# 32x32 block inverses on GpSimd: from the identity on, rows split over 128 partitions

## The edit

The scratch tensors get other layouts, and the inverse starts from the identity in a tile of its own (rows) instead of being made in place. The even rows of each block's inverse lie on partitions 0 to 63 and the odd rows on 64 to 127; each half has its own copy of the block (halves0, loaded twice). The elimination takes 31 columns instead of 30, with t//2+1 rows in each instead of t. The third of the stored columns that nothing reads is stored no more; stores and fetches are 8, 2, 1, 1, 6 and 8 instead of 4, 2, 2, 2, 3 and 4 for each head. The turned blocks are fetched ahead of the others, into t64 and tc2 with the columns in the order even, odd; ScalarE's copies of LA1, LA2 and LB1 follow this order.

```diff
--- before.py
+++ after.py
@@ -58,9 +58,9 @@
 
 def build(nc, x, w_heads, w_out, w_b, w_a, dt_bias, A_log, norm_w, router_w, w_up, w_down, out):
 
-    n_dram = nc.dram_tensor("n_scratch", (4, REP * B * 3, C32, C32), F32).ap()
-    r_dram = nc.dram_tensor("r_scratch", (4, 2 * REP * B, C32, C32), F32).ap()
-    rt_dram = nc.dram_tensor("rt_scratch", (4, 2 * REP * B, C32, C32), F32).ap()
+    n_dram = nc.dram_tensor("n_scratch", (4, 2, REP * B, C32, C32), F32).ap()
+    r_dram = nc.dram_tensor("r_scratch", (2, 4, 2 * REP * B, C32 // 2, C32), F32).ap()
+    rt_dram = nc.dram_tensor("rt_scratch", (2, 4, 2 * REP * B, C32, C32 // 2), F32).ap()
     eg_dram = nc.dram_tensor("eg_scratch", (HK, REP * B * EC), F32).ap()
 
     with ExitStack() as ctx:
@@ -673,9 +673,12 @@
             nm = [sb(f"nm{i}", [P, BH, 2, EC], F32, c3) for i in range(2)]
             halves = [sb(f"halves{i}", [P, NM * C64], F32, c3) for i in range(2)]
 
-            rb = halves[0][C64:P].rearrange("p (i c) -> p i c", c=C32)
-            prod = halves[1][C64:P, 0:256]
-            rbt = halves[1][C64:P].rearrange("p (i c) -> p i c", c=C32)
+            HR = C32 // 2
+            rows = sb("rows", [P, HR * C32 + 136], F32, c3)
+            nb = halves[0][:].rearrange("p (i c) -> p i c", c=C32)
+            rbt = halves[0][:, 0:C32 * HR].rearrange("p (c i) -> p c i", i=HR)
+            rb = rows[:, 0:HR * C32].rearrange("p (i c) -> p i c", c=C32)
+            prod = rows[:, HR * C32:]
             t64 = halves[1][0:C64].rearrange("p (m t) -> p m t", t=C64)
             rf = sb("rf", [P, NM, P], F32, c3)
             zz = sb("zz", [P, NM, P], F32, c3)
@@ -727,7 +730,7 @@
             acc_step = sem("acc_first_head", c3)
             init = sem("heads_init", c3)
             out_sem = sem("out_written", c3)
-            NELIM = 2 * (C32 - 2) + 2
+            NELIM = 2 * (C32 - 1) + 4
 
 
 
@@ -872,35 +875,34 @@
                     at_least(sp, nm_made, 16, n, 16)
                     for q in range(4):
                         first = C32 * q
-                        cols = nm[par][first:first + C32].rearrange("p m w e -> p (m w e)").rearrange("p (k s) -> p k s", s=S)
-                        sp.dma_start(n_dram[q].rearrange("k i x -> i k x"), cols[:, :, first:first + C32]
-                                     ).then_inc(blocks_out_sem, 16)
-                    at_least(sp, blocks_out_sem, 64, n, 64)
-                    at_least(sp, r_out, 32, n, 0)
-                    for c in range(2):
-                        sp.dma_start(rb[2 * NM * c:2 * NM * (c + 1)],
-                                     n_dram.rearrange("q (m k) i x -> k q m (i x)", k=3)[c]).then_inc(rb_in, 16)
+                        cols = nm[par][first:first + C32].rearrange("p m w e -> p (m w e)").rearrange("p (m k s) -> p k m s", k=3, s=S)
+                        for k in range(2):
+                            sp.dma_start(n_dram[q, k].rearrange("m i x -> i m x"), cols[:, k, :, first:first + C32]
+                                         ).then_inc(blocks_out_sem, 16)
+                    at_least(sp, blocks_out_sem, 128, n, 128)
+                    at_least(sp, rt_out, 16, n, 0)
+                    for h in range(2):
+                        sp.dma_start(halves[0][C64 * h:C64 * (h + 1)],
+                                     n_dram.rearrange("q k m i x -> (q k m) (i x)")).then_inc(rb_in, 16)
 
                 def blocks_back(n, it):
                     if isinstance(n, int) and n == 0:
                         sp.wait_ge(init, 3)
                     sp.wait_ge(elim, NELIM * n + NELIM - 1)
-                    for c in range(2):
-                        sp.dma_start(r_dram[:, c * BH:(c + 1) * BH].rearrange("q m i x -> q m (i x)"),
-                                     rb[2 * NM * c:2 * NM * (c + 1)]).then_inc(r_out, 16)
+                    sp.dma_start(r_dram.rearrange("h q m i x -> (h q m) (i x)"), rows[:, 0:HR * C32]).then_inc(r_out, 16)
                     sp.wait_ge(elim, NELIM * n + NELIM)
-                    for c in range(2):
-                        sp.dma_start(rt_dram[:, c * BH:(c + 1) * BH].rearrange("q m i x -> q m (i x)"),
-                                     rbt[2 * NM * c:2 * NM * (c + 1)]).then_inc(rt_out, 16)
-                    sp.wait_ge(r_out, 32 * n + 32)
+                    sp.dma_start(rt_dram.rearrange("h q m c i -> (h q m) (c i)"), halves[0][:, 0:C32 * HR]).then_inc(rt_out, 16)
+                    sp.wait_ge(rt_out, 16 * n + 16)
                     at_least(sp, a_full, 1, it.a_before("U2_1"), 0)
+                    for q, tile, step in ((0, t64[0:C32], C32), (1, t64[C32:C64, :, HR:], C32), (2, tc2[C64:C64 + C32], HR)):
+                        for h in range(2):
+                            sp.dma_start(tile[:, :, h * step:h * step + HR], rt_dram[h, q].rearrange("m c i -> c m i")
+                                         ).then_inc(turned_in, 16)
+                    sp.wait_ge(r_out, 16 * n + 16)
                     for q in range(4):
-                        rows = slice(C32 * q, C32 * (q + 1))
-                        src = r_dram[q].rearrange("m i c -> i m c")
-                        sp.dma_start(rf[rows, :, C32 * q:C32 * (q + 1)], src).then_inc(back_in, 16)
-                    sp.wait_ge(rt_out, 32 * n + 32)
-                    for q, tile in enumerate((t64[0:C32, :, 0:C32], t64[C32:C64, :, C32:C64], tc2[C64:C64 + C32])):
-                        sp.dma_start(tile, rt_dram[q].rearrange("m i c -> i m c")).then_inc(turned_in, 16)
+                        for h in range(2):
+                            sp.dma_start(rf[C32 * q + h:C32 * (q + 1):2, :, C32 * q:C32 * (q + 1)],
+                                         r_dram[h, q].rearrange("m i x -> i m x")).then_inc(back_in, 16)
 
                 load_decays(0)
                 sp.dma_start(wo[:], w_out[0]).then_inc(wo_in, 16)
@@ -943,23 +945,27 @@
 
                 def eliminate(n, it):
 
-                    gp.wait_ge(rb_in, 32 * n + 32)
-
                     if "W" in it.items:
                         gp.wait_ge(head_w_lo, 2 * n + 4)
-                    at_least(gp, rt_out, 32, n, 0)
-                    gp.memset(rb.rearrange("p i c -> p (i c)")[:, 0:C32 * C32:C32 + 1], 1.0).then_inc(elim, 1)
-                    count = 1
-                    for t in range(C32 - 2, 0, -1):
-                        w = C32 - 1 - t
-                        tmp = prod[:, 0:t * w].rearrange("p (i c) -> p i c", c=w)
-                        gp.wait_ge(elim, n * NELIM + count)
-                        gp.tensor_tensor(tmp, rb[:, 0:t, t:t + 1].to_broadcast([4 * NM, t, w]),
-                                         rb[:, t:t + 1, t + 1:].to_broadcast([4 * NM, t, w]), ALU.mult).then_inc(elim, 1)
-                        gp.wait_ge(elim, n * NELIM + count + 1)
-                        gp.tensor_tensor(rb[:, 0:t, t + 1:], rb[:, 0:t, t + 1:], tmp, ALU.add).then_inc(elim, 1)
+                    at_least(gp, elim, NELIM, n, 0)
+                    at_least(gp, r_out, 16, n, 0)
+                    first = n * NELIM
+                    gp.memset(rows[:, 0:HR * C32], 0.0).then_inc(elim, 1)
+                    gp.wait_ge(elim, first + 1)
+                    for h in range(2):
+                        gp.memset(rows[C64 * h:C64 * (h + 1), h:HR * C32:C32 + 2], 1.0).then_inc(elim, 1)
+                    count = 3
+                    gp.wait_ge(rb_in, 32 * n + 32)
+                    for t in range(C32 - 1):
+                        w, r = C32 - 1 - t, t // 2 + 1
+                        tmp = prod[:, 0:r * w].rearrange("p (i c) -> p i c", c=w)
+                        gp.wait_ge(elim, first + count)
+                        gp.tensor_tensor(tmp, rb[:, 0:r, t:t + 1].to_broadcast([P, r, w]),
+                                         nb[:, t:t + 1, t + 1:].to_broadcast([P, r, w]), ALU.mult).then_inc(elim, 1)
+                        gp.wait_ge(elim, first + count + 1)
+                        gp.tensor_tensor(rb[:, 0:r, t + 1:], rb[:, 0:r, t + 1:], tmp, ALU.add).then_inc(elim, 1)
                         count += 2
-                    gp.wait_ge(elim, n * NELIM + count)
+                    gp.wait_ge(elim, first + count)
                     gp.tensor_copy(rbt, rb.rearrange("p i c -> p c i")).then_inc(elim, 1)
 
                 gp.memset(rf[:], 0.0).then_inc(init, 1)
@@ -1046,13 +1052,16 @@
                         elif item == "LA1":
                             a.wait_ge(a_full, it.a(item))
                             bank = it.abank[item]
-                            a.copy(p1[C32:C64].rearrange("p m t -> p (m t)"), bank[C32:C64, :])
-                            a.copy(p1[C64 + C32:P].rearrange("p m t -> p (m t)"), bank[C64 + C32:P, :]).then_inc(a_free, 1)
+                            for end in (C64, P):
+                                ins = a.copy(p1[end - C32:end].rearrange("p m (i h) -> p m h i", h=2),
+                                             bank[end - C32:end].rearrange("p (m h i) -> p m h i", h=2, i=HR))
```

(14 more changed lines are left out.)

## The program it belongs to

```python
def step(St, inp):
    q_t, k_t, v_t, g_t, b_t = inp
    St = St * jnp.exp(g_t)[..., None, None]
    v_old = jnp.einsum('bhk,bhkv->bhv', k_t, St)
    delta = (v_t - v_old) * b_t[..., None]
    St = St + k_t[..., None] * delta[:, :, None, :]
    o = jnp.einsum('bhk,bhkv->bhv', q_t, St)
    return (St, o)
```

## Where the time went without the edit

| | before |
|---|---|
| median of three runs | 1287.56 us |
| the profiled execution: its own time, its span | 1299.38 us, 1297.6 us |
| mean granted TensorE clock | 0.93 |
| TensorE (PE) busy | 1114.2 us, 86% |
| VectorE (DVE) busy | 840.6 us, 65% |
| ScalarE (ACT) busy | 648.8 us, 50% |
| GpSimd (POOL) busy | 653.1 us, 50% |
| the elimination's products and sums, L957 and L960 | 249.8 and 262.8 us busy in 480 each, mean 520 and 547 ns |
| GpSimd idle ahead of the elimination, L951 | 273.0 us in 16 |

### One profiled run, no edit

How to read it: one execution, slowest core, us unless ns; L and a number is a source line. 1 busy time by engine, 2 the same in 40 slices (tenths; PEclk the granted TensorE clock), 3 DMA queues, 4 the chain that set the end, 5 groups by cost and what they waited for, 6 DMA issues and landing times.

```text
span 1297.6 us, 22128 instructions
## 1 busy us (share of the span) xinstructions
PE 1114.2 (86%) x8190; PEld 840.1 (65%) x8190; DVE 840.6 (65%) x1469; ACT 648.8 (50%) x1192; POOL 653.1 (50%) x1076
## 2 busy tenths in 40 slices
PE   4899999855898989899799979897998999698747
PEld 3676666523576776768486757676775768486636
DVE  5532222278776788587959776886879497758304
ACT  3321222144574657376556747573756476466412
POOL 2601000158384838574774758385838555682720
PEclk8989999987897999899989989997999899899959
DMA  9720110231313140413131331303140313212011
GB/s 326 319 96 24 42 45 21 94 103 68 67 59 100 37 127 8 128 32 103 35 99 36 98 84 50 101 33 102 53 113 24 110 32 103 45 64 42 19 31 41
DMA packets 140761, 101.06 MB, mean 78 GB/s; under 512 B 113904, under 2 KB 127856, under 8 KB 137328
## 3 DMA queue, kind: packets, MB, share of 16 engines
q1 hardware_dynamic: 139120, 95.45, 24.8%
q0 software_dynamic: 1536, 4.20, 0.9%
HBM read 75.57 MB, written 24.05 MB: 77 GB/s over the span
## 4 chain that ended last, share of the span: by engine, by line
PE 50%; DVE 23%; issue 5%; ACT 2%; DVEq 0%
DVE conv L1104 7%; DVE nm L1141 7%; PE rv L1369 6%; PE pj L1236 5%; PE ra L1336 5%; PE pj L1237 4%; PE pj L1238 4%; PE rv L1352 4%; DVE eg L1113 4%; PE ra L1326 3%; PE ra L1319 3%; PE rv L1344 2%; PE rv L1353 2%; PE pk L1277 2%; DVE acc L1210 2%
## 5 line engine op out<-in xcount | busy, mean ns | idle before, releaser
L1104 DVE SCALAR_TENSOR_TENSOR conv<-pj,taps,conv 128x510 f32<-128x510 f32 (+2 forms) x384 | 285.2, 744 | 93.3 <-ACT conv L997 82.8
L960 POOL TENSOR_TENSOR halves<-halves 64x30 f32<-64x30 f32 (+14 forms) x480 | 262.8, 547 | 37.6
L957 POOL TENSOR_TENSOR halves<-halves 64x30 f32<-64x30 f32 (+14 forms) x480 | 249.8, 520 | 37.6
L1236 PE MATMUL pj<-xhi,whi 128*128 128x512 f32 x384 | 184.1, 479 | 58.5 <-DVE conv L1104 55.4
L1238 PE MATMUL pj<-xhi,wlo 128*128 128x512 f32 x384 | 158.7, 413 | 0.0
L1237 PE MATMUL pj<-xlo,whi 128*128 128x512 f32 x384 | 158.6, 413 | 0.0
L1369 PE MATMUL rv<-wo,gated 128*128 128x256 f32 x512 | 152.7, 427 | 1.7 <-DVE acc L1210 1.4
L1141 DVE SCALAR_TENSOR_TENSOR nm<-pk,wneg,eg 128x512 f32<-128x512 f32 (+1 forms) x256 | 139.5, 606 | 14.5 <-PE pk L1280 14.4
L1236 PEld LDWEIGHTS pj<-xhi,whi 128*128 128x128 f32 x384 | 76.2, 198 | 111.7 <-DVE conv L1104 67.4
L997 ACT ACTIVATE conv<-pj,taps 128x512 f32<-128x512 f32 x128 | 87.6, 685 | 108.4 <-PE pj L1238 107.6
L951 POOL MEMSET halves<- 64x32 f32 x16 | 2.4, 152 | 273.0 <-DMA halves<-n_scratch 273.0
(11 more groups left out here) (197 smaller groups left out, 2210.8 us busy)
## 6 DMA issues: line engine op xcount, KB each, us to landing
eg<-eg_scratch SPq DMA_DIRECT2D x16, 1536.0 KB
wraw<-w_heads SPq DMA_DIRECT2D x16, 776.0 KB
w1a<-w_up SPq DMA_DIRECT2D x10, 1024.0 KB, 6.9
n_scratch<-nm SPq DMA_DIRECT2D x64, 96.0 KB, 2.8
w2a<-w_down SPq DMA_DIRECT2D x8, 512.0 KB
wo<-w_out SPq DMA_DIRECT2D x16, 256.0 KB
halves<-n_scratch SPq DMA_DIRECT2D x32, 128.0 KB, 2.5
r_scratch<-halves SPq DMA_DIRECT2D x32, 128.0 KB
```

What stands on the lines that cost most here:

```text
L957: gp.tensor_tensor(tmp, rb[:, 0:t, t:t + 1].to_broadcast([4 * NM, t, w]), rb[:, t:t + 1, t + 1:].to_broadcast([4 * NM, t, w]), ALU.mult).t ...
L960: gp.tensor_tensor(rb[:, 0:t, t + 1:], rb[:, 0:t, t + 1:], tmp, ALU.add).then_inc(elim, 1)
L1104: v.scalar_tensor_tensor(out=y, in0=it.pbank[item][:, :, 0:S - s], scalar=taps[par][:, piece(j)[0], KS - 1 - s:KS - s], in1=y, op0=ALU.mul ...
L1236: te.matmul(bank, whi[par][w], xhi[:, k, cols], start=(k == 0), stop=False)
```

## Forecast, written ahead of the run

The prediction took TensorE's waits at LA1, for the chain from the masks through scratch memory and GpSimd's elimination, as the bound: 1287.6 - 8 (last head) - 52 (loop) = 1228 us, range 1203 to 1262.

## Measured

New time over old: 0.9692, so faster.

| | before | after |
|---|---|---|
| median | 1289.32 us (4 runs, 1286.76 to 1294.43) | 1250.55 us (4 runs, 1247.23 to 1251.96) |
| ratio, 95% interval | | 0.9692, 0.9669 to 0.9716 |
| profiled execution: its own time, its span | 1299.38, 1297.6 us | 1249.67, 1247.8 us |
| mean granted clock | 0.93 | 0.955 |
| GpSimd's products and sums of the elimination | 249.8 and 262.8 us | 189.1 and 197.3 us |

The account below looks back on a forecast made before the run.

Parts of the forecast that it names:

- What bounds: TensorE stands still ahead of LA1, where the chain from masks nm through scratch memory and GpSimd's elimination ends last: 41.5 us in-loop.
- GpSimd's cost by elements, not by partitions: GpSimd's elimination: some 190 ns fixed plus 2 ns per element in a partition; about 8 us less, turning copy 1 us less.
- The transfers: Scratch stores and fetches: more and smaller ones cost about 3 us; fetching the turned blocks first gives back 2.
- The last head, 8 us: Last head, where no other work covers the wait at LA1: the chain gets 8 us shorter, so it gains 8 us.
- The loop, three quarters of 70 us: Seven in-loop LA1 waits vanish: 41.5 us plus 28 us of clock; three quarters counted, 52 us, as VectorE is close behind.
- The strongest way to the other side: Added transfers stretch the chain beyond GpSimd's saving, say 3 us net in each of 15 heads: about 1330 us; slower 0.05.

## Looking back

### Why the prediction was right, and where it was off

It foretold a gain of 60 us, 1287.6 to 1228; the kernel gained 38.8 us, from 1289.3 to 1250.6 (ratio 0.9692, 0.9669 to 0.9716). The direction, the main cause and the range (1203 to 1262) held. The term that missed is what the loop would give: 52 us were foretold and 31 came.

**What bounds: right.** The main cause of the gain is that GpSimd's elimination, the longest piece of the chain from the masks nm to LA1, got shorter. With six of its longest columns left out and nothing else changed, the kernel before took 1218.5 us (ratio 0.9453). TensorE had waited at LA1 for 65.3 us in eight waits; with the change one is left, 16.6 us, in the last head.

**GpSimd's cost by elements, not by partitions: right.** About 8 us less in each head were foretold for the columns and 1 us for the turning copy. The columns went from 512.6 to 386.4 us in 16 heads, 7.9 us each, on 128 partitions instead of 64; the copy from 2.02 to 1.11 us on average.

**The transfers: right in the sum, off in what the order gives.** Two terms stood there: 3 us for more and smaller transfers, and 2 us back for the turned blocks' earlier fetch. From the stores to the first product took 3.3 us more in the last head (7.8 to 11.1 us) and 2.6 us more on average (8.1 to 10.6), and behind the elimination the last head's chain got 1.7 us shorter. What the order gives depends on the stores ahead of it. With the order alone changed in the kernel before, the time stayed as it was (0.9999, 0.9981 to 1.0017). With the order undone in the changed kernel, LA1 of the last head came 11.4 us behind the copy instead of 6.9, later than the 8.6 us before the change, but the time, 1250.8 us, was the same within 3 us. So the 1.7 us need both the order and the new stores, and the kernel's gain does not hang on the order. The stores now go out as one transfer from all 128 partitions. Rates of all transfers over 505 to 532 us of the kernel with only the order changed (40 slices of 0.675 us; the two pairs of stores, from 64 partitions, are the run of about 100 from the fifth on):

```profile
GB/s 0 24 24 61 91 103 103 109 103 103 79 0 4 118 144 121 106 115 185 120 80 199 71 0 73 273 322 322 279 382 364 455 219 18 18 18 0 0 0 0
```

And of the changed kernel over 1185 to 1203 us (slices of 0.45 us; the stores are the four above 160):

```profile
GB/s 0 0 0 0 0 0 0 0 0 0 0 0 0 0 0 314 269 168 378 37 0 0 57 53 51 69 55 64 55 52 63 21 62 70 18 95 68 34 44 0
```

The turned blocks are fetched 3.1 us behind the first store's issue (1190.98 to 1194.09), where it was 7.4 us (1239.20 to 1246.55). How much of this the spread over the partitions does, apart from the larger transfer, wasn't tried.

**The last head, 8 us: nearly right.** It gave 6.9 us, and 1.0 us went again behind LA1, where LA2 waited 1.9 us for rf.

**The loop, three quarters of 70 us: this is the step that missed.** The 70 us were 41.5 us of waits at LA1 in the loop and 28 us for the low clock behind them. The waits did vanish, all of them, but the loop gained 31 us instead of 52. The prediction cut its 70 us to three quarters on the ground that VectorE is close behind, without a row that gave the size. With the elimination alone shortened the loop gained 61.6 us (845.1 to 783.5), so that ground would have justified a cut of about a ninth, not a quarter. The engine that it named was the right one, as the lost time does come through VectorE, but the reason was another. What took much of the rest is a collision that the change itself made. The last two scans of a head's decays (D3) stand on VectorE ahead of a convolution, and TensorE waits for this convolution. The elimination now ends just ahead of the scans, and GpSimd's next work, the subtraction for the weights (wlo, 128x1536), starts together with them. VectorE in one head after the change:

```profile
494.27 0.48 DVE L1220 SCALAR_TENSOR_TENSOR acc<-rv,fr,acc 128x256 f32<-128x256 f32 x1
494.67 4.46 DVE L1123 TENSOR_TENSOR_SCAN eg<-eg,start 128x256 f32<-128x256 f32 x2
499.05 2.28 DVE L1114 SCALAR_TENSOR_TENSOR conv<-pj,taps,conv 128x510 f32<-128x510 f32 x3
```

GpSimd beside it:

```profile
493.36 1.08 POOL L969 COPY halves<-rows 128x512 f32<-128x512 f32 x1
494.59 0.20 POOL L941 COPY taps<-wraw 128x16 f32<-128x16 f32 x1 [0.15 <-POOL halves L969]
494.75 3.83 POOL L943 TENSOR_TENSOR wlo<-wraw,whi 128x1536 fp32r<-128x1536 f32 x1
```

And TensorE, at its next projection, with the windows around it (busy us of PE, PEld, DVE, ACT, POOL, then PEclk):

```profile
501.38 0.79 PE L1246 MATMUL pj<-xhi,whi 128*128 128x512 f32 x1 [4.96 <-DVE conv L1114]
```

```profile
497.00:501.00 4.00, 0.00 (x0) 0.00 (x0) 3.93 (x4) 0.55 (x2) 2.35 (x4) 0.86 0.54 52
501.00:505.00 4.00, 3.62 (x9) 2.86 (x10) 3.96 (x8) 1.86 (x4) 0.00 (x0) 0.50 0.35 55
505.00:509.00 4.00, 4.00 (x72) 2.69 (x71) 3.83 (x7) 0.70 (x4) 0.00 (x0) 0.78 0.09 12
```

Two scans take 4.46 us where 1.4 us is usual. TensorE stands idle for 5.0 us and then runs at a granted clock of 0.50, 1.2 GHz: the price that the waits at LA1 had before the change (granted clocks of 0.50 and 0.56 in the 8 us behind one), paid at another place. Behind the first LA1, 13 of the 56 pairs of scans now fall together with the subtraction, at 1.67 us for each scan of them, while the others take 0.74. Before the change 6 pairs did, at 0.91 us. With the subtraction held back until the scans are done, the changed kernel took 1227.6 us, and the same wait in the kernel before gave nothing (1.0000, 0.9983 to 1.0018). So 23 us are shown to be lost here, of the 32 us between the change and the kernel with only the elimination shortened (1218.5 us); the forecast of 1228 us was met by the kernel with the wait, not by the change. In the traces the loop went with this wait from 814.1 to 798.5 us, half of the way to 783.5. What the remaining 9 us of the medians are stays open. A candidate is that, with the subtraction held back, LA2 waits 19.2 us for the fetches into rf; it wasn't tried.

The Trainium skill, SBUF — State Buffer, section Who interferes with whom, states that a VectorE instruction with two SBUF inputs contends with a GpSimd instruction that reads SBUF, that the port pair they share is an exclusive lock, and that the issue order decides which of them blocks. By that rule the trace agrees: the scan has both inputs (eg and start) in SBUF, and the second scan above ends 0.55 us behind the subtraction (494.75 + 3.83 = 498.58, the pair at 499.13 us), where a scan alone takes 0.66. In all 13 other pairs of this trace that meet the subtraction, it started first, and the first scan ended 0.55 us behind it, while masks and convolutions, with one input in PSUM, kept their means (606 and 744 ns, before and after).

Part of the collision's timing is again the change's own: behind its eight stores and two double loads the elimination starts 2.6 us later on average than behind four stores. With the elimination shortened in the old layouts, 12 pairs of scans met the subtraction, but at 0.98 us for each scan. That the later start makes this difference is read from these traces and wasn't tested by itself.

**The strongest way to the other side**, the added transfers outweighing GpSimd's gain (1330 us), did not come: they cost 3.3 us against 8.4.

### What to carry to other kernels

A wait that ends last in many rounds can be worth its full length and the clock behind it: here, of 69.5 us (41.5 us of waits in the loop and 28 us estimated for the clock behind them), 61.6 us were really to be had. But when an engine finishes sooner, look at what it does next, and beside what: here a long GpSimd subtraction met VectorE scans with two SBUF inputs on the critical path, and one semaphore wait that kept them apart was worth 23 us. A transfer moved ahead in a queue brings nothing while the data that it fetches are still being stored: with stores that took 5.0 us the fetch came 0.3 us sooner and the time stayed the same.

### What the runs showed of the hardware

- GpSimd's time for a product or sum goes by elements in a partition, the same on 64 and on 128 partitions: 250 ns at 30 elements and 690 ns at 240 on 64, 240 ns at 31 on 128, 3.48 us at 1536 on 128.
- A scan of 128x256 takes 0.66 us at best and 3.86 us at worst, beside GpSimd's subtraction, which took 3.83 us there and 3.5 us elsewhere. A scan that waits for the subtraction ends 0.55 us behind it. The 16 sums that add the experts' rows (all inputs in SBUF, 128x256) took 11.1 us beside the long steps of the old elimination and 7.9 us beside the short first steps of the new one; this wasn't tested by itself.
- A 256 KB store from 64 partitions, in two transfers, ran at about 100 GB/s and let its fetch start 4.6 us behind its issue (1239.20 to 1243.80); from 128 partitions in one transfer it landed in 2.0 us. Which of the two, the partitions or the larger transfer, makes the difference wasn't tried.
